# A layer of attention and experts: the product with the values three instead of two groups behind its scores

## The edit

The product of group s with the values stands behind the score tiles of group s+3 instead of s+2, in the lists of all engines. In tiles: behind tiles 10, 14, 18, 20, 21, 25, ... instead of 9, 10, 14, 18, 20, 21, .... A head's last product then stands behind a group of two tiles, and one tile is left between it and the next head's first product, where there were two tiles. The last three products instead of two stand behind the first step of the other feed-forward part that follows the pass. No instruction is added or removed.

```diff
 ACT_TILES = 2
-AV_LAG = 2
+AV_LAG = 3
```

## The program it belongs to

```python
logits = jnp.einsum('bqhd,bkhd->bhqk', q, k) * scale
logits = jnp.where(causal[None, None], logits, -jnp.inf)
attn = jax.nn.softmax(logits, axis=-1)
ao = jnp.einsum('bhqk,bkhd->bqhd', attn, v).reshape(b, l, d)
x = x + ao @ w_o
...
g = jax.nn.silu(jnp.einsum('td,edi->tei', x_flat, w1))      # experts on the attention's output
u = jnp.einsum('td,edi->tei', x_flat, w3)
```

## Baseline

| | before |
|---|---|
| median of 3 runs | 786.17 us (784.23 to 787.71) |
| profiled execution, its own time | 784.81 us |
| span in the profile | 783.1 us |
| TensorE (PE) busy | 719.0 us (92%) |
| VectorE (DVE) busy | 558.5 us (71%) |
| ScalarE (ACT) busy | 380.0 us (49%) |
| GpSimd (POOL) busy | 345.6 us (44%) |

### Profiler output for the unedited kernel

One profiled execution on the slowest core, in us unless ns is written; L12 is line 12 of the kernel. 1 busy time (PEld: TensorE's weight loads), 2 busy tenths in 40 slices (PEclk: granted clock), 3 DMA queues, 4 the chain that ended last, 5 costly groups with the idle time before them and its releaser, 6 DMA issues.

```text
span 783.1 us, 13894 instructions
## 1 busy us (share of the span) xinstructions
PE 719.0 (92%) x5093; PEld 571.3 (73%) x5093; DVE 558.5 (71%) x1173; ACT 380.0 (49%) x732; POOL 345.6 (44%) x337
## 2 busy tenths in 40 slices
PE   3789998999999899999899999888999979999996
PEld 2578874598877278887448876636899968888885
DVE  6776995466697748589756789747775679786755
ACT  4345127634424835512664441285476655364563
POOL 5454134452323525413444338743042678644433
PEclk9999999999999999999999999999999999999998
DMA  6812000100100100200010042210476641100000
GB/s 198 294 69 79 1 1 4 60 1 9 68 1 4 59 2 1 76 1 1 3 59 1 1 162 88 75 43 1 143 246 236 191 123 28 54 1 28 1 28 28
DMA packets 32195, 48.35 MB, mean 62 GB/s; under 512 B 3648, under 2 KB 26752, under 8 KB 31872
## 3 DMA queue, kind: packets, MB, share of 16 engines
q1 hardware_dynamic: 28048, 38.18, 14.8%
q0 software_dynamic: 3072, 8.39, 3.4%
q10 hardware_dynamic: 1008, 0.88, 0.4%
HBM read 27.32 MB, written 19.92 MB: 60 GB/s over the span
## 4 chain that ended last, share of the span: by engine, by line
PE 59%; DVE 19%; POOL 7%; issue 6%; ACT 5%; DMA 2%; SPq 1%; DVEq 0%; POOLq 0%; ACTq 0%
PE PS L552 36%; PE PS L1970 3%; PE PS L1935 3%; PE PS L2101 3%; POOL x_sort L963 2%; PE PS L1956 2%; PE PS L2078 2%; ACT union L1470 2%; POOL hid_l L648 2%; POOL union L1114 2%; PE PS L1920 2%; PE PS L1933 2%; DVE acc L657 1%; DVE hid_t L643 1%; DVE mx L1737 1%
## 5 line engine op out<-in xcount | busy, mean ns | idle before, releaser
L648 POOL TENSOR_TENSOR hid_l<-hid_t,hid_h 128x512 fp32r<-128x512 f32 x64 | 89.0, 1391 | 185.0 <-ACT hid_h L638 184.8
L552 PE MATMUL PS<-xTh,Wh 128*128 128x512 f32 x256 | 110.6, 432 | 3.0 <-ACT hid_t L632 1.7
L1737 DVE TENSOR_REDUCE mx<-PS 128x1 f32<-128x384 f32 (+3 forms) x176 | 102.6, 635 | 14.2 <-PE PS L1935 13.7
L638 ACT ACTIVATE hid_h<-hid_t 128x512 fp32r<-128x512 f32 x64 | 40.3, 630 | 135.5 <-DVE hid_t L643 135.5
L552 PE MATMUL PS<-xTh,Wl 128*128 128x512 f32 x256 | 101.9, 398 | 0.0
L552 PE MATMUL PS<-xTl,Wh 128*128 128x512 f32 x256 | 101.3, 396 | 0.0
L552 PE MATMUL PS<-Wh,hid_h 128*128 128x256 f32 x256 | 78.7, 308 | 5.8 <-POOL hid_l L648 5.8
L632 ACT ACTIVATE hid_t<-PS 128x512 f32<-128x512 f32 x64 | 37.9, 593 | 87.9 <-PE PS L552 87.8
L1470 ACT ACTIVATE union<-PS 128x512 f32<-128x512 f32 (+1 forms) x144 | 68.1, 567 | 16.1 <-PE PS L1956 15.8
L643 DVE TENSOR_TENSOR hid_t<-hid_t,PS 128x512 f32<-128x512 f32 x64 | 43.9, 685 | 43.2 <-PE PS L552 43.0
L552 PE MATMUL PS<-Wl,hid_h 128*128 128x256 f32 x256 | 73.2, 286 | 0.0
(11 more groups left out here) (318 smaller groups left out, 1923.2 us busy)
## 6 DMA issues: line engine op xcount, KB each, us to landing
wraw<-w_ffn_dram SPq DMA_DIRECT2D x8, 768.0 KB, 4.8
wraw<-x_sort SPq DMA_DIRECT2D x24, 256.0 KB, 3.2
y_sort<-oTs SPq DMA_DIRECT2D x24, 256.0 KB
x_sort<-oTs SPq DMA_DIRECT2D x1, 4096.0 KB, 15.7
unit_raw<-w_moe_dram SPq DMA_DIRECT2D x1, 3072.0 KB, 11.5
acc<-x_dram SPq DMA_DIRECT2D x4, 512.0 KB, 7.5
x_sort<-oTs SPq DMA_DIRECT2D x1, 2048.0 KB, 21.5
out_dram<-yout SPq DMA_DIRECT2D x4, 512.0 KB, 2.9
```

The costliest lines, as they stand in the source:

```text
L552: ins = eng.matmul(psum, lhs, rhs, start=first and n == 0, stop=last and n == 3 * len(pairs) - 1)
L638: eng.activation(hid_h[n % 2][m][:, :], hid_t[h % 2][:, :], ACT.Copy).then_inc(XS["hi_done"], 1)
L648: eng.tensor_tensor(hid_l[n % 2][m][:, :], hid_t[h % 2][:, :], hid_h[n % 2][m][:, :].bitcast(F32), ALU.subtract).then_inc(XS["lo_done"], 1)
L1737: emptied(dve.tensor_reduce(mx[:, t, h:h + len(heads)], bank[:, 0:len(heads) * w].rearrange("p (j q) -> p j q", q=w), AX.X, ALU.max), RING ...
```

## Timing with the edit

New time over old: 1.0058, so slower.

The changed kernel takes 790.19 us (median of 20 runs, 786.03 to 792.92) where the kernel before takes 785.80 us (median of 20 runs beside it, 783.87 to 788.08): a ratio of 1.0058, 95% interval 1.0046 to 1.0071, so it is slower by 4.4 us. The busy time of VectorE, ScalarE and GpSimd hardly moved (558.5 to 560.2, 380.0 to 378.6, 345.6 to 341.1 us). TensorE's busy time grew from 719.0 to 724.6 us with the same 5,093 products, and its mean granted clock over the span fell from 0.986 to 0.975.

The account below looks back on a forecast made before the run. TensorE, nearest its limit in the four second passes (about 96 us), was taken as the bound, so only its idle and hidden time could return. -5 + 2.5 - 1 + 1.5 = -2 us gave 784.0 us, between 778.0 and 789.5.

Parts of the forecast that it names:

- VectorE's preparation of weights: Second passes, ahead of the copy between heads: this work gets somewhat more time, perhaps 1 us back.
- The mask's waits: Second passes, products waiting for GpSimd's masking: about 5 of 5.7 us expected back.
- Each ordinary gap between two heads: TensorE's wait for VectorE's copy, filled by one tile instead of two: about 0.2 us more at each of 12, 2.5 in all.
- Each pass was to lose 0.4 us at its end: One more product behind the step that waits for the lent banks: 0.4 us each, 1.5 us in all.
- The terms besides the copy's delay: Second passes: -5 us for mask waits, +2.5 for gaps between heads, +1.5 for pass ends.
- ScalarE's waits for score tiles: Second passes, 15.8 us: should shrink, but nothing counted because ScalarE is not the limit.
- The way named for slower: Copies behind VectorE's weight work, last exponentials awaited: 1.2 us more at 12 gaps and ends, about 791 us; slower: chance 0.19.

## Afterwards

### Why the prediction was wrong: the copy's place in VectorE's own list

The main cause of the measured slowdown is that the change left VectorE's choice of the experts (which experts the tokens of the batch before go to) standing ahead of a copy for which TensorE waits, and moved the last step of the choice, four additions, there as well. Each of the four batches has a second pass, numbered 0 to 3 here, in which VectorE copies a head's sums out of a bank; TensorE's first product of the next head with the values waits for that copy. In passes 1 and 2, which hold a choice, TensorE therefore waited 3.38 us for the first copy, where it had waited 1.24 and 1.25, and behind that idle time its granted clock stood at 0.50. These passes became 3.1 and 3.5 us longer, from 28.34 and 28.46 us. With the choice moved out of them the same change took 781.24 us instead of 790.19, faster than the kernel before at 785.83. With the additions put ahead of the copy and the old distance kept, the kernel before slowed to 793.68.

Point by point:

- The forecast was 784.0 us, with a range up to 789.5; measured were 790.19. The step that failed is the one that counted 1 us as a gain because "VectorE's preparation of weights ... gets somewhat more time before the copy". The copy did come two tiles later in the list, but a step of the choice was listed at a tile in between, and VectorE was already late: in the trace of before it came to that copy with no idle time. Later in the list meant more work ahead of it. In place of 1 us back, the waits for the first copy alone grew by 2.1 us in each of two passes: the copy began 1.7 us later in the pass, and TensorE, which had one tile fewer to do, stood there 0.4 us sooner.
- The work was misnamed, too. The longest waits before, 1.24 and 1.25 us, hung on the choice of the experts: with the choice moved ahead of the first pass and the old distance kept, they were 0.27 us. The reason given for the gain held in one place only, at the third copy of pass 3, where VectorE weighs the experts: that wait fell from 1.07 to 0.55 us.
- The half clock behind the wait was in no term of the sum. With the wait filled by extra products, the copy still behind the whole choice, the kernel took 786.26 us, 3.9 us less than the change. The two passes became 2.5 and 3.0 us shorter than in the change, of which 0.4 us each came from a copy that began sooner and the rest from the clock. In the changed kernel's pass 2 the group behind the wait took 1.93 us; the same group took 1.06 us at full clock.
- The mask's waits were forecast to give back about 5 of 5.7 us; 4.0 came back. This step held in its mechanism, and was sized 1 us too high.
- Each ordinary gap between two heads was to grow by 0.2 us. It did: from 0.27 to 0.34 us of idle before to 0.48 to 0.55 after.
- Each pass was to lose 0.4 us at its end. Instead the stretch from the third to the fourth copy became shorter, from 5.40 to 4.91 us in pass 0.
- The distance itself was sized too low. The terms besides the copy's delay came to -5 + 2.5 + 1.5 = -1 us; with the choice moved out of the passes, distance three took 781.24 us and distance two 785.80, that is -4.6 us, and the four passes alone lost 6.0 us. Between these two kernels the waits for masks fell by 5.1 us and those for copies grew by 1.9, which is 3.2 of the 6.0; the other 2.8 us were in no term. ScalarE's waits for score tiles, 15.2 us in the one and 7.3 in the other, were counted as nothing because ScalarE is not the busiest engine. That they hid a part of the gain is likely and not shown; how much of it is ScalarE's was not isolated.
- The way named for slower, at about 791 us, put copies behind other work of VectorE, which is what happened. The rest of it did not: the price fell on two gaps and not on 12, the waits for masks did not stay, and the work was the choice and not the weights. Nor does the 791 follow from its own terms, as 12 times 1.2 us on top of 784 are about 798. That it lies so near the 790.19 is luck.

What stays open: the two passes with the choice and the two without add up to +3.9 us, the median moved by 4.4, and the kernel with the choice moved lost 6.6 us in its passes but 4.6 in its median. The difference lies outside the passes, where stretches at half clock come in every profile, some in the same places and others not. As an estimate, one minus the granted clock, added up over windows of 1 us outside the passes (pass 3 counted from its first score tile like the others, which leaves their sum at +3.9 us), comes to 9.6 us in the profile of the kernel before and to 12.4 in that of the change; these 2.8 us more and the 3.9 of the passes make up 6.7 of the 6.8 us between the two spans (783.1 and 789.9 us). For the change with the choice moved it is 17.8 us, in a profile that was the slowest of ten executions (785.91 us, the fastest 776.83). Whether the change shifts these stretches was not tried.

### What to carry to other kernels

When a step is moved in a list that several engines walk, write out the new order for each engine, not only for the busy one: ask what now stands ahead of every instruction that another engine waits for, and whether that engine arrives there idle or late. An instruction that begins with no idle time before it, while another engine waits for it, is already late, and what is put ahead of it comes back as a wait: here additions of 1.58 us put ahead of such a copy, with the old distance kept, made the wait 1.7 us longer. Price a longer idle stretch of TensorE with the slower work behind it, too: here the half clock behind two waits of 3.38 us was nearly half of what their passes lost against the same change with the choice moved away. Where such a wait cannot be removed, see whether useful work can fill it.

### What was not expected of the hardware

The length of the idle stretch alone does not tell whether the clock falls. With distance three and only the additions put back behind the copy, waits of 1.89 and 1.67 us were each followed by a granted clock of 0.50; with distance two and the additions ahead of the copy, a wait of 2.97 us was followed by 0.50 in one pass and by 1.00 in the other; in the kernel before, 1.24 us was followed by 1.00. Once down, the clock cost 1.5 us (3.2 against 1.7 us longer, in the two passes with the same wait) to about 2.6 us per fall (the change against the same kernel with its wait filled, less 0.4 us for a copy that began sooner).

Extra work made a kernel faster: with twelve products of 512 columns, which took 2.76 us, put into the longest wait of TensorE in each of two passes, the clock stayed at 1.00 behind the wait, and the kernel took 786.26 us instead of 790.19.
